# Attention with fp32r parts of q and k, two heads in separate halves of TensorE's rows

## The chip, the cores and the metric

The kernel runs on one core of a Trainium2 chip. The metric is the device time of one execution in microseconds; three executions of the kernel before took 3195.23, 3195.85 and 3199.91 us.

## What is computed

One transformer block on x of shape (8, 1024, 256), in fp32. The change touches the first half, a causal attention with 16 heads of 16 columns:

```python
qkv = layernorm(x) @ W_packed + b_packed           # (8, 1024, 768)
q, k, v = heads(split(qkv))                        # 16 heads of 16
scores = einsum('bhqd,bhkd->bhqk', q, k) / 4
probs = softmax(where(causal, scores, -inf))
attn = einsum('bhqk,bhkd->bhqd', probs, v)
x = x + layernorm(joined(attn) @ W_out + b_out)
```

The second half is a soft mixture of experts (dispatch, experts, combine), which the change leaves alone.

## The kernel before, in words

The program is a row of stages, each a block of five engine programs that are written out by hand and tied by semaphores; between stages all engines meet.

**Projection** (`project_qkv`). Sixteen units of 512 tokens. TensorE turns the normalised tokens, multiplies them with W for q and k (transposed, four tiles of 128 rows by 512 tokens) and for v. To keep fp32 accuracy with bf16 matmuls, q and k are stored in three bf16 parts: ScalarE writes the first (L353), VectorE subtracts it (L309) and rounds the rest to the second (L311), GpSimd makes the third (L269). SP stores them (L238) and v with a column of ones beside each head (L241).

**Attention** (`attend`). The work is cut into 32 quads: four heads of one batch. For each quad SP loads the parts so that a score is one matmul over six pairs of parts (`Q_PART`, `K_PART`, 96 rows) plus three rows that carry minus the maximum of each query (99 rows). There are two passes over the scores. In the first, `row_chunk` (L689) makes the scores of 128 queries against all earlier keys in `row_ps` (two buffers), adds the causal mask on the diagonal by one more matmul (L703), and VectorE reduces them to a maximum per query (L637). The maxima of a quad are split in three bf16 parts by `split_maxima` (L649), turned on TensorE (L712), copied to `shift_T` (L647) and loaded as the three extra rows (L546). In the second pass `scores` (L725) makes transposed scores, with keys in the partitions, in `col_ps` (three buffers); ScalarE exponentiates (L599), GpSimd masks the diagonal (L584), and `pv` (L744) multiplies with v and the ones, four heads in four quarters of TensorE's columns. ScalarE evacuates the sums (L607).

One TensorE program interleaves both passes: in the body of quad q it makes the scores and P times V of quad q and the row scores of quad q+2. `ORDER` lists the twelve blocks of 128 keys, P times V three blocks behind the scores. `paced_rows` says how many row chunks stand after each score matmul. Row scores of quads 0 and 1 stand ahead of the loop; the bodies of the last two quads have none. At the start VectorE fills the rows 96 to 127 of one k tile (L666) and ScalarE copies them to three more (L612).

**Close** (`close_attention`). SP reads back the denominators (L830), VectorE inverts them (L843), and for each unit of 512 tokens SP loads numerators (L875) and the inverses, spread over the rows of a head (L876); GpSimd multiplies (L908), TensorE applies `W_out`.

## Time and profile before

| what | us |
|---|---|
| three timed executions, median | 3195.85 |
| profiled execution, in all | 3191.3 |
| its span | 3189.5 |
| TensorE busy | 2930.0 |
| VectorE busy | 2261.5 |
| ScalarE busy | 1445.4 |
| GpSimd busy | 765.8 |

The profile is of one execution. Busy time is an average over stages with different limits, so the stages have to be read one by one. The projection lies from the start to about 205 us, the attention from 211 to 1287, the close to about 1560; the rest is dispatch, experts and combine. PE is TensorE, PEld its weight loads, DVE VectorE, ACT ScalarE, POOL GpSimd, SP the engine that issues the DMAs. A matmul's record is longer than the step to the next one, since matmuls are pipelined; an fp32 matmul leaves two records, a bf16 or fp32r one leaves one.

### The profile page before, as it was taken

Reading aid. Unit: us, or ns where it says so; the run is one execution under the profiler, and the core shown is the slowest. Engines: PE = TensorE matmul, PEld = TensorE weight load, DVE = VectorE, ACT = ScalarE, POOL = GpSimd, SP = SyncE. Lnnn points to the kernel's source line nnn. Section 1 sums busy time; section 2 is a strip of 40 time slices with the busy share of each in tenths; the row PEclk is TensorE's granted clock in tenths of the full one; section 3 lists DMA queues with packets and bytes.
Section 4 is the critical chain, followed back from the end, with each engine's and each line's share of the span. In section 5 each row is a group of like instructions: output and inputs, shape, how many; then the busy total and the mean of one; then the engine's idle time right before and its main releaser. Section 6 shows DMA issues by size and latency. Waiting matters only on the chain. (4 is left out here: it accounts for less than half of the span.)

```text
span 3189.5 us, 57742 instructions
## 1 busy us (share of the span) xinstructions
PE 2930.0 (92%) x20896; PEld 2052.0 (64%) x20896; DVE 2261.5 (71%) x3172; ACT 1445.4 (45%) x2420; POOL 765.8 (24%) x833
## 2 busy tenths in 40 slices
PE   8969999999999998599699999999999995999998
PEld 4633333333333333255488888888888885999998
DVE  7977776777767774288678887788887883555554
ACT  4534766767667677000122233232332322565564
POOL 4530212121212122244222222222222220010111
PEclk9977999999999999565799999999999998999999
DMA  6783545454536360466534433344333344555663
GB/s 211 267 220 64 90 78 91 77 91 79 90 68 100 69 101 21 148 193 183 178 75 121 94 92 89 87 98 111 93 88 86 87 120 155 210 201 203 211 212 107
DMA packets 364918, 395.53 MB, mean 124 GB/s; under 512 B 19537, under 2 KB 316882, under 8 KB 354258
## 3 DMA queue, kind: packets, MB, share of 16 engines
q1 hardware_dynamic: 364754, 393.15, 48.5%
q8 instruction: 126, 2.06, 0.3%
q14 instruction: 38, 0.31, 0.0%
HBM read 224.01 MB, written 168.30 MB: 123 GB/s over the span
## 5 line engine op out<-in xcount | busy, mean ns | idle before, releaser
L637 DVE TENSOR_REDUCE att_mx<-att_row_ps 128x1 f32<-128x1024 f32 (+7 forms) x768 | 710.6, 955 | 280.3 <-PE att_row_ps L703 268.2
L599 ACT ACTIVATE att_probs<-att_col_ps 128x512 f32<-128x512 f32 (+3 forms) x1536 | 675.2, 492 | 352.1 <-PE att_col_ps L725 339.9
L1231 PE MATMUL disp_ring<-moe_phi,moe_xfT 128*128 (+1 forms) x4096 | 487.5, 278 | 31.8 <-ACT disp_kept L1194 27.0
L1231 PEld LDWEIGHTS disp_ring<-moe_phi,moe_xfT 128*128 128x128 f32 x4096 | 480.7, 194 | 51.2 <-ACT disp_kept L1194 35.0
L700 PE MATMUL att_row_ps<-att_k,att_q 96*128 96x512 bf16 (+3 forms) x1536 | 459.9, 343 | 54.1 <-DMA att_k<-parts 25.1
L725 PE MATMUL att_col_ps<-att_q,att_k 99*128 99x512 bf16 (+3 forms) x1536 | 455.9, 336 | 40.7 <-ACT att_probs L599 20.5
L1218 POOL TENSOR_TENSOR disp_probs<-disp_probs,disp_inverse 128x1024 f32<-128x1024 f32 x128 | 301.1, 2352 | 797.4 <-DVE disp_inverse L1147 797.4
L1245 PE MATMUL disp_slots_ps<-disp_xf,disp_probs 128*128 128x256 f32 x2048 | 466.6, 381 | 5.9 <-POOL disp_probs L1218 5.9
L1199 ACT ACTIVATE disp_probs<-disp_probs 128x1024 f32<-128x1024 f32 x128 | 135.3, 1057 | 741.9 <-DVE disp_probs L1131 741.9
L1245 PEld LDWEIGHTS disp_slots_ps<-disp_xf,disp_probs 128*128 128x128 f32 x2048 | 381.8, 191 | 54.1 <-POOL disp_probs L1218 6.9
L725 PEld LDWEIGHTS att_col_ps<-att_q,att_k 99*128 99x128 bf16 x1536 | 142.6, 98 | 359.3 <-issue 250.0
L744 PE MATMUL att_o_ps<-att_probs,att_v 128*32 128x512 f32 (+3 forms) x3072 | 332.9, 506 | 0.0
L1586 PE MATMUL comb_o_ps<-comb_y_hi,comb_hi 128*128 128x256 f32 x1024 | 301.1, 294 | 15.6 <-DVE comb_lo L1518 11.1
L1518 DVE TENSOR_TENSOR comb_lo<-comb_turned,comb_hi 128x1024 fp32r<-128x1024 f32 x128 | 156.6, 1224 | 215.3 <-ACT comb_hi L1448 215.3
L1586 PE MATMUL comb_o_ps<-comb_y_lo,comb_hi 128*128 128x256 f32 x1024 | 290.7, 284 | 0.0
L1586 PE MATMUL comb_o_ps<-comb_y_hi,comb_lo 128*128 128x256 f32 x1024 | 290.2, 283 | 0.0
L583 POOL TENSOR_TENSOR att_gate<-att_gate 1x1 f32<-1x1 f32 x256 | 46.9, 183 | 878.5 <-ACT att_probs L599 878.5
L700 PEld LDWEIGHTS att_row_ps<-att_k,att_q 96*128 96x128 bf16 x1536 | 146.7, 99 | 171.2 <-DVE att_mx L637 90.6
L1142 DVE TENSOR_REDUCE disp_total<-disp_probs 128x128 f32<-128x1024 f32 x128 | 248.2, 1939 | 0.3 <-issue 0.3
L1125 DVE TENSOR_REDUCE disp_batch_max<-disp_ring 128x128 f32<-128x1024 f32 x128 | 156.6, 1224 | 103.5 <-PE disp_ring L1231 103.5
L703 PE MATMUL att_row_ps<-att_maskb,all_identb 128*128 128x128 bf16 x1024 | 225.0, 226 | 0.0
L1586 PEld LDWEIGHTS comb_o_ps<-comb_y_hi,comb_hi 128*128 128x128 f32 x1024 | 196.8, 192 | 16.2 <-DVE comb_lo L1518 11.5
(114 smaller groups left out, 3856.1 us busy)
## 6 DMA issues: line engine op xcount, KB each, us to landing
logits<-disp_kept SPq DMA_DIRECT2D x128, 512.0 KB, 5.1
comb_rows<-logits SPq DMA_DIRECT2D x64, 1024.0 KB, 5.2
parts<-qkv_parts SPq DMA_DIRECT2D x64, 384.0 KB, 2.8
att_q<-parts SPq DMA_DIRECT2D x192, 128.0 KB, 5.0
att_k<-parts SPq DMA_DIRECT2D x192, 128.0 KB, 7.6
v_ones<-qkv_v_ones SPq DMA_DIRECT2D x16, 1024.0 KB, 5.5
att_v<-v_ones SPq DMA_DIRECT2D x32, 512.0 KB, 10.3
att_T<-att_o_sb SPq DMA_DIRECT2D x32, 512.0 KB, 3.2
```

The source lines that it names most:

```text
L599: ins = act.activation(probs[i][:, h, 0:width], col_ps[slot][:, 0:width], ACT.Exp, scale=float(HD) ** -0.5)
L637: ins = dve.tensor_reduce(dst, src, AX.X, ALU.max)
L700: ins = pe.matmul(dst, q_rows[g][0:SCORE_ROWS, h, qt * P:(qt + 1) * P], k_rows[g][0:SCORE_ROWS, h, k0:k0 + width], start=True, stop=True)
L703: ins = pe.matmul(row_ps[slot][:, bank, width - P:width], identb[:, :], maskb[:, :], start=False, stop=True, skip_group_check=True)
L725: pe.matmul(col_ps[slot][:, 0:width], k_rows[g][0:SCORE_ROWS + SHIFT_ROWS, h, kt * P:(kt + 1) * P], q_rows[g][0:SCORE_ROWS + SHIFT_ROWS, h ...
L744: ins = pe.matmul(o_ps[h * HPAD:(h + 1) * HPAD, first:HALF], v_ones[g][:, kt, h * HPAD:(h + 1) * HPAD], probs[i][:, h, 0:width], start=(kt ...
L1125: step.done(dve.tensor_reduce(batch_max[:, :], ring[slot][:, :, :].rearrange("p b n -> p n b"), AX.X, ALU.max))
L1142: step.done(dve.tensor_reduce(total[:, :], buf(t).rearrange("p b n -> p n b"), AX.X, ALU.add))
L1218: pool.tensor_tensor(probs[t % NPROB][:, :, :], probs[t % NPROB][:, :, :], inverse[t % 2][:, :].unsqueeze(1).to_broadcast([P, B, P]), ALU. ...
L1231: ins = pe.matmul(ring[slot][:, b, :], xfT[:, e, b * S + t * P:b * S + (t + 1) * P], phi_sb[:, e, bass.ds(c * P, P)], start=(e == 0), stop ...
L1245: ins = pe.matmul(slots_ps[:, b, :], probs[t % NPROB][:, b, :], xf[:, b * MT + t, :], start=(t == 0 and b % 2 == 0), stop=(t == MT - 1), s ...
L1586: ins = pe.matmul(o_ps[t % 2][:, 0:E], p[s][:, c, :], q[k][:, at, :], start=(at == 0 and p is hi and q is y_hi), stop=(at == CHUNKS - 1 an ...
```

## The change

q and k are kept in two parts of fp32r (a 4-byte kind), so a score needs three pairs of parts: 48 rows, or 51 with the three rows of the maximum. Two heads lie in one tile, one in the partitions from 0, one from 64. Row scores are made in groups of two heads and at most 512 keys; each head writes its own bank, and one reduction serves both. For queries from 512 on the keys come in two groups, and one more maximum joins them (`mx_far`). The mask takes four matmuls of 64 rows for two heads. v keeps one column group of ones for two heads. Where the denominators lie changes with that, so the close stage loads each half of its rows apart. All k tiles get their ones from VectorE, ahead of the first load.

```diff
-Q_PART = (0, 0, 1, 1, 0, 2)
-K_PART = (0, 1, 0, 1, 2, 0)
+PARTS = 2
+Q_PART = (0, 0, 1)
+K_PART = (0, 1, 0)
+BAND = P // 2
...
-                        dve.tensor_tensor(rest[c][:, :], qk[c][:, :], parts[k][c][:, 0, :], ALU.subtract).then_inc(rest_ready, 1)
-                        dve.wait_ge(rest_ready, ONE + QKT * u + c + 1)
-                        dve.tensor_copy(parts[k][c][:, 1, :], rest[c][:, :]).then_inc(part1_ready, 1)
+                        dve.tensor_tensor(parts[k][c][:, 1, :], qk[c][:, :], parts[k][c][:, 0, :].bitcast(F32),
+                                          ALU.subtract).then_inc(part1_ready, 1)
...
-        q_rows = [sb(f"q{g}", [P, QUAD, S], BF16) for g in range(NQUAD)]
-        k_rows = [sb(f"k{g}", [P, QUAD, S], BF16) for g in range(NQUAD)]
+        q_rows = [sb(f"q{g}", [P, PAIRS, S], F32R) for g in range(NQUAD)]
+        k_rows = [sb(f"k{g}", [P, PAIRS, S], F32R) for g in range(NQUAD)]
...
-        groups = [(qt, (h,)) for qt in reversed(range(HALF // P, QT)) for h in range(QUAD)]
-        groups += [(qt, (h, h + 1)) for qt in reversed(range(HALF // P)) for h in range(0, QUAD, 2)]
+        groups = [(qt, pair, c) for qt in reversed(range(QT)) for pair in range(PAIRS) for c in reversed(range(qt // NEAR + 1))]
...
-                    at += block_columns(k)[2]
+                    at += block_columns(k)[2] + P
                     marks.append(at)
-                at += QUAD * block_columns(kv)[2]
-            columns = [(qt + 1) * P * len(heads) + 64 for qt, heads in groups]
+            columns = [2 * group_columns(gi) + P for gi in range(NG)]
...
-                            sp.dma_start(rows[i * HD:(i + 1) * HD, :, :],
-                                         src.rearrange("(h r) n -> r h n", r=HD)).then_inc(loaded[g], 16)
+                            for ab in range(2):
+                                sp.dma_start(rows[ab * BAND + i * HD:ab * BAND + (i + 1) * HD, :, :].bitcast(F32),
+                                             src.rearrange("(h a r) n -> a r h n", a=2, r=HD)[ab]).then_inc(loaded[g], 16)
...
+                sp.wait_ge(ones_ready, ONE + ONES)
                 for g in range(3):
                     load(g, g, 0, used=False)
...
-                act.wait_ge(ones_ready, ONE + 2)
-                for g in range(1, NQUAD):
-                    act.activation(ones_rows(g), ones_rows(0), ACT.Copy).then_inc(ones_copied, 1)
...
-                    ins = dve.tensor_reduce(dst, src, AX.X, ALU.max)
+                    far = qt >= NEAR and c == 0
+                    dst = mx_far[:, :, pair, qt - NEAR] if far else mx[:, :, pair, qt]
+                    ins = dve.tensor_reduce(dst, row_ps[slot][:, :, 0:group_columns(gi)], AX.X, ALU.max)
...
+                    step.done(dve.tensor_tensor(mx[:, :, :, NEAR:QT], mx[:, :, :, NEAR:QT], mx_far[:, :, :, :], ALU.max))
...
-                dve.memset(ones_rows(0), TWO_ONES).then_inc(ones_ready, 1)
+                for g in range(NQUAD):
+                    for ab in range(2):
+                        dve.memset(k_rows[g][ab * BAND + BAND // 2:(ab + 1) * BAND, :, :].bitcast(F32), 1.0).then_inc(ones_ready, 1)
...
+                def row_group(q, g, gi):
+                    qt, pair, c = groups[gi]
+                    slot, width = gi % 2, group_columns(gi)
+
+                    pe.wait_ge(row_used[slot], ONE + use(q, gi))
+                    diagonal = c == qt // NEAR
+                    for ab in range(2):
+                        ins = pe.matmul(row_ps[slot][:, ab, 0:width],
+                                        band(q_rows[g], ab, SCORE_ROWS, pair, slice(qt * P, (qt + 1) * P)),
+                                        band(k_rows[g], ab, SCORE_ROWS, pair, slice(c * HALF, c * HALF + width)), start=True, stop=True)
                     if diagonal:
+                        for j in range(2):
+                            for ab in range(2):
+                                half = slice(ab * BAND, (ab + 1) * BAND)
+                                ins = pe.matmul(row_ps[slot][:, ab, width - P:width], pick[half, j, :], maskb[half, j, :],
+                                                start=False, stop=True, skip_group_check=True)
...
-                    pe.matmul(col_ps[slot][:, 0:width], k_rows[g][0:SCORE_ROWS + SHIFT_ROWS, h, kt * P:(kt + 1) * P],
-                              q_rows[g][0:SCORE_ROWS + SHIFT_ROWS, h, q0:q0 + width], start=True, stop=True
+                    pair, ab = h // 2, h % 2
+                    pe.matmul(col_ps[slot][:, 0:width],
+                              band(k_rows[g], ab, SCORE_ROWS + SHIFT_ROWS, pair, slice(kt * P, (kt + 1) * P)),
+                              band(q_rows[g], ab, SCORE_ROWS + SHIFT_ROWS, pair, slice(q0, q0 + width)), start=True, stop=True
                               ).then_inc(col_ready[slot], 1)
...
-                        sp.dma_start(num[k][:, t, :], rows[t, :, 0:HD, :]).then_inc(in_ready[k], 16)
-                        sp.dma_start(inv[k][:, t, :], inverses[t].unsqueeze(1).to_broadcast([TB, HD, HALF])).then_inc(in_ready[k], 16)
+                        for a in range(2):
+                            sp.dma_start(num[k][of_parity(a), t, :], rows[t, :, 3 * a, :, :]).then_inc(in_ready[k], 16)
+                            sp.dma_start(inv[k][of_parity(a), t, :],
+                                         inverses[t, :, a].unsqueeze(1).to_broadcast([TB // 2, HD, HALF])).then_inc(in_ready[k], 16)
```

`band(rows, ab, count, pair, columns)` is the slice of a tile that starts at partition 64 times `ab`.

How the order moves is plainest on TensorE, in the first block of the body of a quad (att_col_ps are the scores, att_row_ps the row scores and masks, att_o_ps is P times V; ISA and REGISTER_ALU rows only set up a wait). Before:

```order
L725 MATMUL att_col_ps<-att_q,att_k 128x512
L697 ISA
L700 MATMUL att_row_ps<-att_k,att_q 128x512
L725 MATMUL att_col_ps<-att_q,att_k 128x512
L700 MATMUL att_row_ps<-att_k,att_q 128x512
L703 MATMUL att_row_ps<-att_maskb,all_identb 128x128
L725 MATMUL att_col_ps<-att_q,att_k 128x512
L724 REGISTER_ALU
L725 MATMUL att_col_ps<-att_q,att_k 128x512
L700 MATMUL att_row_ps<-att_k,att_q 128x512
L737 ISA
L744 MATMUL att_o_ps<-att_probs,att_v 32x512 x4
```

And now, in the same place, up to the first matmuls of the next block:

```order
L723 MATMUL att_col_ps<-att_q,att_k 128x512
L694 MATMUL att_row_ps<-att_k,att_q 128x512 x2
L701 MATMUL att_row_ps<-att_maskb,att_pick 128x128 x4
L723 MATMUL att_col_ps<-att_q,att_k 128x512 x2
L694 MATMUL att_row_ps<-att_k,att_q 128x512 x2
L723 MATMUL att_col_ps<-att_q,att_k 128x512
L743 MATMUL att_o_ps<-att_probs,att_v 32x512 x4
L723 MATMUL att_col_ps<-att_q,att_k 128x512
L694 MATMUL att_row_ps<-att_k,att_q 128x512 x2
L701 MATMUL att_row_ps<-att_maskb,att_pick 128x128 x4
```

Row matmuls now come two in a row, one for each half, with four masks behind them; the four scores of a block are still mostly apart.

The second place is VectorE at the start of attention. Before:

```order
L666 MEMSET att_k 32x2048
L637 TENSOR_REDUCE att_mx<-att_row_ps 128x1 x16
L637 TENSOR_REDUCE att_mx<-att_row_ps 128x2 x8
L656 TENSOR_SCALAR att_shift<-att_mx 128x32
L657 TENSOR_SCALAR att_neg<-att_mx 128x32
```

And now, from the fills on (the two kinds of reduction alternate up to the sixteenth):

```order
L664 MEMSET att_k 32x2048 x8
L631 TENSOR_REDUCE att_mx<-att_row_ps 128x2
L631 TENSOR_REDUCE att_mx_far<-att_row_ps 128x2
L631 TENSOR_REDUCE att_mx<-att_row_ps 128x2
L631 TENSOR_REDUCE att_mx_far<-att_row_ps 128x2
```

Their end, and the chain that follows:

```order
L631 TENSOR_REDUCE att_mx_far<-att_row_ps 128x2
L631 TENSOR_REDUCE att_mx<-att_row_ps 128x2 x8
L649 TENSOR_TENSOR att_mx<-att_mx,att_mx_far 128x4x4
L652 TENSOR_SCALAR att_shift<-att_mx 128x2x16
L653 TENSOR_SCALAR att_neg<-att_mx 128x32
```

There are eight fills where there was one, still 24 reductions, and one more step in the chain.

## Rows read from the trace of the kernel before

**Rows 1.** Stretches: length, busy PE, PEld, DVE, ACT, POOL, clock, DMA share, GB/s.

```profile
100.00:200.00 100.00, 99.25 (x349) 60.47 (x347) 96.94 (x217) 55.21 (x88) 54.47 (x44) 1.00 0.78 267
...
250.00:260.00 10.00, 8.55 (x27) 2.58 (x25) 9.40 (x15) 0.00 (x0) 0.00 (x0) 0.50 0.30 56
...
280.00:290.00 10.00, 9.83 (x43) 2.82 (x43) 3.81 (x4) 6.61 (x13) 0.77 (x2) 0.72 0.00 0
...
303.00:333.00 30.00, 28.75 (x218) 11.47 (x215) 22.38 (x30) 21.41 (x49) 5.77 (x16) 1.00 0.53 90
...
1370.00:1380.00 10.00, 10.00 (x25) 6.25 (x25) 8.03 (x28) 1.09 (x2) 3.66 (x3) 0.50 0.78 226
```

**Rows 2.** ScalarE in order of time, evacuations of attention: start, length, instruction.

```profile
303.21 0.60 ACT L607 ACTIVATE att_o_sb<-att_o_ps 128x512 f32<-128x512 f32 x1
...
333.93 0.60 ACT L607 ACTIVATE att_o_sb<-att_o_ps 128x512 f32<-128x512 f32 x1
...
1238.95 0.60 ACT L607 ACTIVATE att_o_sb<-att_o_ps 128x512 f32<-128x512 f32 x1 [0.21 <-PE att_o_ps L744]
```

**Rows 3.** TensorE in order of time, inside the body of one quad.

```profile
701.26 1.06 PE L744 MATMUL att_o_ps<-att_probs,att_v 128*32 128x512 f32 x8
702.26 0.39 PE L725 MATMUL att_col_ps<-att_q,att_k 99*128 99x512 bf16 x1
702.48 0.38 PE L700 MATMUL att_row_ps<-att_k,att_q 96*128 96x512 bf16 x1
702.70 0.22 PE L703 MATMUL att_row_ps<-att_maskb,all_identb 128*128 128x128 bf16 x1
702.76 0.38 PE L700 MATMUL att_row_ps<-att_k,att_q 96*128 96x512 bf16 x1
...
719.08 0.43 PE L744 MATMUL att_o_ps<-att_probs,att_v 128*32 128x128 f32 x8
719.44 0.23 PE L725 MATMUL att_col_ps<-att_q,att_k 99*128 99x128 bf16 x1
```

**Rows 4.** TensorE in order of time, the combine stage, matmuls of fp32r operands.

```profile
2902.70 0.28 PE L1586 MATMUL comb_o_ps<-comb_y_hi,comb_lo 128*128 128x256 f32 x1
2902.82 1.03 PE L1572 MATMUL comb_turned<-all_ident,comb_rows 128*128 128x128 f32 x8
2903.61 0.36 PE L1586 MATMUL comb_o_ps<-comb_y_hi,comb_hi 128*128 128x256 f32 x1
```

**Rows 5.** TensorE and SP's queue in order of time, the projection and its end.

```profile
143.19 7.03 PE L380 MATMUL qkv_qk_ps<-qkv_xnT,qkv_w 128*128 128x512 f32 x16
...
154.38 7.03 PE L380 MATMUL qkv_qk_ps<-qkv_xnT,qkv_w 128*128 128x512 f32 x16
...
196.35 3.62 PE L390 MATMUL qkv_v_ps<-qkv_w,qkv_xnT 128*128 128x256 f32 x16
...
203.04 0.48 SPq L241 DMA_DIRECT2D v_ones<-qkv_v_ones  x1
```

**Rows 6.** Groups by shape, the reductions: busy us, mean ns, idle before and releaser.

```profile
L637 DVE TENSOR_REDUCE att_mx<-att_row_ps 128x2 f32<-128x1024 f32 x64 | 78.0, 1221 | 4.3 <-PE att_row_ps L703 0.7
...
L637 DVE TENSOR_REDUCE att_mx<-att_row_ps 128x2 f32<-128x512 f32 x64 | 41.5, 688 | 8.8 <-PE att_row_ps L703 8.8
...
L637 DVE TENSOR_REDUCE att_mx<-att_row_ps 128x2 f32<-128x256 f32 x64 | 25.9, 426 | 4.3 <-PE att_row_ps L703 0.7
```

**Rows 7.** All engines in order of time, the start of attention.

```profile
211.05 2.70 SPq L538 DMA_DIRECT2D att_q<-parts  x6
...
211.55 1.76 DVE L666 MEMSET att_k<- 32x2048 f32 x1 [8.86 <-PEq L65]
...
225.10 1.01 PE L700 MATMUL att_row_ps<-att_k,att_q 96*128 96x512 bf16 x2 [25.13 <-DMA att_k<-parts]
```

**Rows 8.** All engines in order of time, the start of the close stage.

```profile
1308.37 0.60 SPq L876 DMA_DIRECT2D close_inv<-inverse  x1
...
1317.04 2.34 POOL L908 TENSOR_TENSOR close_num<-close_num,close_inv 128x1024 f32<-128x1024 f32 x1 [23.80 <-DMA close_inv<-inverse]
```

More of the change, by code:

```diff
@@ L93, in flat, with load_constants @@
     return ap.rearrange("p a b -> p (a b)")
-def load_constants(nc, place, ident, identb, mask):
+def load_constants(nc, place, ident, identb):
     made = place.sem("made")
@@ L444, in attend, with group_columns @@
         TURNED = (slice(0, SHIFT_ROWS * QUAD * QT), 1, slice(HALF - P // 2, HALF))
[L445 removed]
+        def group_columns(gi):
+            qt, _, c = groups[gi]
+            return min(HALF, (qt + 1) * P - c * HALF)
+        assert TURN_AT % 2 == 0 and group_columns(TURN_AT) <= HALF - P // 2
         blocks = [(1, kt) for kt in range(KT)] + [(0, kt) for kt in range(KT // 2)]
@@ L492, in attend @@
         MASKED = [masked_before(NB + i) for i in range(NPROB)]
-        def chunks_of(g):
-            qt, heads = groups[g]
-            n = (qt + 1) * P
-            if len(heads) == 2:
-                return [(heads[i], i, 0, n, i == 1) for i in range(2)]
-            return [(heads[0], 0, 0, HALF, False), (heads[0], 1, HALF, n - HALF, True)]
         def use(q, gi):
@@ L517, in quad_loop, with band @@
                 body(B - 1, g, g < NQUAD - 2, g < NQUAD - 3)
-        TWO_ONES = 1 + 0x3F80 / 2 ** 23
-        def ones_rows(g):
-            return k_rows[g][SCORE_ROWS:P, :, :].rearrange("p h n -> p (h n)").bitcast(F32)
+        def band(rows, ab, count, pair, columns):
+            return rows[ab * BAND:ab * BAND + count, pair, columns]
         place.start_sems()
@@ L1614, in block_kernel @@
         identb = place.sb("identb", [P, P], BF16)
-        with Place(nc, "mask") as m:
-            mask = m.sb("mask", [P, P])
-            load_constants(nc, place, ident, identb, mask)
-            project_qkv(nc, x, w_packed, b_packed, ident, parts, v_ones)
-            attend(nc, parts, v_ones, identb, mask, att_T)
+        load_constants(nc, place, ident, identb)
+        project_qkv(nc, x, w_packed, b_packed, ident, parts, v_ones)
+        attend(nc, parts, v_ones, identb, att_T)
         row_max = place.sb("row_max", [P, S // P, B])
```

182 lines of the change are left out of this document (87 added, 95 removed).

## The prediction

> **What bounds the kernel now.** I read three views: the busy time by stretch (to see which engine fills each stage, and at what clock), the order in time of one piece of the attention, and the groups by shape, for the price of one instruction.
>
> The stretches [rows 1] show three regimes. In the projection (100 to 200) TensorE is busy 99.25 of 100 us. At the start of attention (250 to 260) it runs at 0.50 of its clock and VectorE is the fuller engine. In the attention proper (303 to 333) TensorE is busy 28.75 of 30 us at full clock, VectorE 22.38, ScalarE 21.41. A busy TensorE proves little, since records overlap, so I add up what one quad (four heads of one batch) must stream.
>
> Evacuations of the output mark the quads [rows 2]: from 303.21 to 333.93 is one quad, 30.7 us. The last quad that is worked beside row scores ends at 1238.95; by the loops, 30 of 32 quads have this full mixture.
>
> Starts of neighbours in time [rows 3] give TensorE's steps: a score or row matmul of 512 columns 0.22 us, the 128-column mask 0.06, a P times V of four heads 1.00 at 512 and 0.36 at 128 columns. Widths between are taken on the line: 0.17 and 0.12 for 384 and 256 columns, 0.79 and 0.57 for P times V. A quad has twelve blocks, of widths 512 six times and 384, 256 and 128 twice each, so its 48 score matmuls take 24x0.22 + 8x0.17 + 8x0.12 + 8x0.06 = 8.1 us. The 48 row matmuls have the same widths: 8.1. The 32 masks take 1.9, P times V 6x1.00 + 2x(0.79 + 0.57 + 0.36) = 9.4. **TensorE's demand is 27.5 us.** VectorE's is 22.4 x 30.7/30 = 22.9, about 24.1 if the gaps in its chain of small steps are put at 1.2 (an estimate); ScalarE's 21.9. So TensorE bounds the quad, and 30.7 - 27.5 = 3.2 us are waits between engines that share two row buffers and three score buffers.
>
> **The change, part by part.** *Scores.* Before, bf16 in 96 or 99 rows; now fp32r in 48 or 51 rows of one half. The combine stage already runs fp32r: its 256-column matmul at 2902.70 is followed 0.12 us later, as bf16 at that width, and eight 128x128 transposes of fp32 take from 2902.82 to 2903.61, 0.10 each [rows 4]. So 512, 384 and 256 columns keep their price; 128 columns I put at 0.12 instead of 0.06, since no fp32 step in these rows is shorter than 0.10. Score matmuls have row matmuls between them in the order, so I give them no pairing: 24x0.22 + 8x0.17 + 16x0.12 = 8.6 us.
>
> *Row scores and masks.* The two heads of a group now come back to back in the two halves. If the halves run side by side, 24 pairs cost 12x0.22 + 4x0.17 + 8x0.12 = 4.3 us instead of 8.1. If not, 24x0.22 + 8x0.17 + 16x0.12 = 8.6. The masks become 64 matmuls: 1.9 us paired, 3.8 unpaired. No matmul of before uses row halves. The nearest row is P times V, whose four heads use column quarters: at 512 columns four fp32 heads take 1.00 us [rows 3] where one by one, at the projection's 0.43 us per record (16 records in 7.03) [rows 5], they would take 3.4. Parts of the array do run side by side there, so I take the pairing as given and keep the other end for the range. The Trainium skill ("TensorE: Matmul & The Clock Gate", measured speedup under packing) gives 3.07 times for four row quarters, not four; an estimate with two halves at 1.54 would make rows and masks 8.1 us and TensorE 26.1.
>
> P times V stays at 9.4 (its weights are 32 columns as before). TensorE's demand: 8.6 + 4.3 + 1.9 + 9.4 = **24.2 us**, against 27.5.
>
> *Maxima.* VectorE still has 24 reductions over the same 18432 columns. By their prices [rows 6] they are now 12 of 1024 (1.221), four of 768 (0.957, between its neighbours), four of 512 (0.688), four of 256 (0.426): 22.9 us, as before. One small maximum joins the chain (about 0.2). VectorE's demand is 24.3, and it is now level with TensorE; ScalarE keeps 21.9.
>
> So the highest demand falls from 27.5 to 24.3. I let the 3.2 us of waits stand: **27.5 us a quad, 3.2 less, times 30 quads: -96 us.** Bounds: 24.3 (no waits at all, -192) and what TensorE would need without pairing (the first rival). The two last quads make no row scores and keep their time. The two at the start are VectorE's, at 0.50 clock, and unchanged.
>
> *Start of attention.* Now eight fills of 32x2048 on VectorE stand before the first load: 8 x 1.76 = 14.1 us. Before, the loads were issued at 211.05, beside the single fill from 211.55, and TensorE began at 225.10 when they had landed [rows 7]. Loads now start at 225.6: +14.6 us on the path, since nothing else can run. The loads have half as many descriptors of twice the length; if that speeds their 14 us, up to 5 come back.
>
> *Projection.* A unit takes 11.2 us of TensorE (143.19 to 154.38) and ends at 199.97; the last store is issued 3.1 us later, at 203.04 [rows 5]. The bf16 cast on VectorE and the subtraction on GpSimd go; both ran beside TensorE. What comes back is the tail (about 2 us), a store of v of 768 KB in place of 1024 (about 1 of the 8 us from its issue to the next stage's first load [rows 5, 7]), and, as an estimate, 2 us of waits on VectorE. Together -5, between 0 and -8. A unit moves 3.33 MB instead of 3.07; the DMA share of 0.78 [rows 1] grows to 0.84 at the same speed, still under full.
>
> *Close.* Eight loads instead of four stand before the first unit's products: SP took about 0.6 us for one, and GpSimd waited for the last until 1317.04 [rows 8]: +2.4 us. Three more weight loads issue under the reciprocal. Later units are loaded three ahead: 0, at worst +10.
>
> **Sum** against the profiled execution (3189.5 span, 3191.3 in all, 4.5 under the median of 3195.85, or 0.14%): -96 + 14.6 - 5 + 2.4 = -84, so 3107 us.
>
> **Rivals.** *The halves don't run side by side* (the change doesn't do what it says): scores 8.6, rows 8.6, masks 3.8, P times V 9.4: 30.4 us, with 3.2 of waits 33.6 a quad, +2.9 x 30 = +87. With the other terms (+12) it gives 3290: slower. It decides when rows and masks together cost over 27.5 - 8.6 - 9.4 = 9.5 us, against 6.2 paired and 12.4 alone. For it: no row shows row halves. Against: P times V.
>
> *Weight loads bound the pairs.* If the loads of the two halves go one by one, at 0.12 us for fp32r and 0.06 for a mask, no pair is under 0.24: rows 24x0.24 = 5.8, masks 3.8, TensorE 27.6 us, all the gain of streaming gone: 30.8 a quad, 3206 us. For it: in the combine stage 256 columns and 0.12 are just what a load allows; against: at 512 columns a pair needs only 0.22 anyway, and half hidden loads leave 3160. The Trainium skill speaks for it (same page, weight-path performance modes): fast weight load is not for FP32, and a load takes its columns over 1.2 GHz, an estimate of 107 ns for 128.
>
> *The clock stays low.* TensorE was at 0.50 (1.2 GHz) while its row matmuls waited for VectorE, rose to 0.72 once scores and P times V joined (280 to 290, busy 9.83), and was at 0.50 again in the close stage though its records fill 10.00 of 10 us [rows 1]. Now a score uses half the rows and TensorE has more slack, and no row shows what the clock does then. At 1.2 GHz its demand is 2 x (24.2 - 1.8) + 1.8 = 46.6 us (1.8 for twelve fixed gaps of 0.15): in a third of the quads that is 10 x 22.3 on 3107, some 3330; in all of them far more.
>
> *The waits shrink.* With TensorE no longer the highest and orders matched to VectorE, waits of 1 us leave 25.3 a quad: -162, so 3041. Against: three engines nearly level block each other more, not less.
>
> **How the numbers follow.** Forecast 0.55; waits shrink 0.12; weight loads 0.14 (nearly half of it at 3160, faster); halves one by one 0.10; low clock 0.07; no change by two effects that cancel 0.02. Within 0.2%, about what a measurement of this kernel can tell, I put 0.05. Faster is then 0.55 + 0.12 + 0.06 = 0.73, slower 0.22. The likeliest case by itself spans 3050 to 3160. The range takes in the shrunken waits and the halves one by one, from 3035 to 3290; outside it lie the low clock and the edges, some 0.16.
>
> **What would show it.** Right: two row matmuls of a pair start within a few hundredths of a us, evacuations of a quad 27 to 28 us apart, VectorE over 85% busy in the body at clock 1.00, first row matmul near 235 us. Wrong: the second of a pair starts 0.22 after the first; pairs 0.24 apart whatever their width; a granted clock under 0.9 in the body; TensorE starting attention before 230.

## The result, and the profile after

The changed kernel takes 3214.18 us (median of four runs, 3211.76 to 3220.78) where the kernel before takes 3195.54 (four runs beside them, 3193.92 to 3199.91): a ratio of 1.0059, with a 95% interval of 1.0041 to 1.0077. It is slower, by 0.6%; 3107 was forecast. The profiled execution of the changed kernel has a span of 3209.7 us, 20.2 more than the 3189.5 of before.

ScalarE in order of time, evacuations of attention in the changed kernel (start, length, instruction):

```profile
325.24 0.60 ACT L607 ACTIVATE att_o_sb<-att_o_ps 128x512 f32<-128x512 f32 x1
...
1112.76 0.60 ACT L607 ACTIVATE att_o_sb<-att_o_ps 128x512 f32<-128x512 f32 x1 [0.27 <-PE att_o_ps L743]
...
1142.12 0.60 ACT L607 ACTIVATE att_o_sb<-att_o_ps 128x512 f32<-128x512 f32 x1 [0.27 <-PE att_o_ps L743]
...
1211.07 0.60 ACT L607 ACTIVATE att_o_sb<-att_o_ps 128x512 f32<-128x512 f32 x1
...
1253.50 0.60 ACT L607 ACTIVATE att_o_sb<-att_o_ps 128x512 f32<-128x512 f32 x1
...
1286.80 0.60 ACT L607 ACTIVATE att_o_sb<-att_o_ps 128x512 f32<-128x512 f32 x1 [4.12 <-PE att_o_ps L743]
```

They answer to [rows 2]. A plain quad (one at clock 1.00 that is not the return of the loop over batches) falls from 30.73 to 29.33 us; 1112.76 to 1142.12 is one. The six quads at a return fall from 36.4 to 34.1 us on average. And yet the last evacuation stands at 1286.80, where it stood at 1286.83 before. What the quads gain is lost on both sides of them:

| stage, us | before | after | difference | forecast |
|---|---|---|---|---|
| to the second evacuation of the first quad | 313.86 | 325.24 | +11.4 | +9.6 |
| the next 29 quads | 925.1 | 885.8 | -39.3 | -96 (for 30) |
| the last two quads | 47.9 | 75.7 | +27.8 | 0 |
| close, to the last sum with x | 252.1 | 269.8 | +17.7 | +2.4 |
| the rest | 1650.6 | 1653.1 | +2.5 | 0 |

TensorE in the last two quads, which make no row scores (start:end, length, busy and records, clock, DMA share, GB/s). First before, then the changed kernel:

```profile
1238.95:1266.79 27.84, 23.16 (x147) 0.94 0.06 21
1266.79:1286.83 20.04, 16.72 (x131) 1.00 0.07 27
```

```profile
1211.07:1253.50 42.43, 37.30 (x147) 0.50 0.04 14
1253.50:1286.80 33.30, 30.49 (x132) 0.50 0.04 16
```

The same number of matmuls, now at 1.2 GHz (0.50); before, the clock was at 2.4 GHz for nearly all of the two quads (0.94 and 1.00). A stretch of the changed kernel, columns as in [rows 1]:

```profile
1112.00:1142.00 30.00, 28.78 (x274) 14.44 (x271) 23.66 (x33) 21.63 (x52) 6.21 (x17) 1.00 0.52 86
```

In the body of a quad TensorE is as busy as before (28.78 of 30 us, 28.75 in [rows 1]) although it streams less; records overlap, so their sum does not measure the stream. TensorE in order of time, inside quads of the changed kernel, beside [rows 3]:

```profile
727.91 0.50 PE L694 MATMUL att_row_ps<-att_k,att_q 48*128 48x512 f32 x2
728.26 0.40 PE L723 MATMUL att_col_ps<-att_q,att_k 51*128 51x512 f32 x1
...
730.73 0.40 PE L694 MATMUL att_row_ps<-att_k,att_q 48*128 48x512 f32 x2
730.96 0.33 PE L723 MATMUL att_col_ps<-att_q,att_k 51*128 51x384 f32 x1
...
750.58 0.49 PE L723 MATMUL att_col_ps<-att_q,att_k 51*128 51x512 f32 x1
750.58 0.38 PE L694 MATMUL att_row_ps<-att_k,att_q 48*128 48x256 f32 x1
...
750.91 0.28 PE L694 MATMUL att_row_ps<-att_k,att_q 48*128 48x256 f32 x1
...
752.71 0.33 PE L694 MATMUL att_row_ps<-att_k,att_q 48*128 48x128 f32 x2
752.87 0.29 PE L701 MATMUL att_row_ps<-att_maskb,att_pick 64*128 64x128 bf16 x4
```

The halves do work side by side, but not always as pairs of row matmuls. The two row matmuls from 727.91 are done together in 0.50 us and the next step starts 0.34 after them, those from 730.73 make way after 0.23; one alone took 0.22 before. At 750.58 the first row matmul of a pair runs beside the score ahead of it, in the other half, and its partner starts only at 750.91. Of some 550 pairs in the body whose two records are there, at clock 1.00, about 220 start within 0.02 us of each other; in about 215 others the first runs beside the score ahead.

Waits from 320 to 1210 (who waited for whom: us in total, times, longest), before and then in the changed kernel:

```profile
ACT att_probs L599 <- PE att_col_ps L725: 254.8, 439, 3.5
DVE att_mx L637 <- PE att_row_ps L703: 229.4, 313, 4.4
...
PEld att_row_ps L700 <- DVE att_mx L637: 63.4, 117, 0.8
PEld att_col_ps L725 <- ACT att_probs L599: 37.3, 88, 0.6
```

```profile
ACT att_probs L599 <- PE att_col_ps L723: 255.6, 356, 3.6
...
DVE att_mx L631 <- PE att_row_ps L701: 164.5, 157, 3.6
PEld att_col_ps L723 <- ACT att_probs L599: 120.9, 256, 0.8
...
PEld att_row_ps L694 <- DVE att_mx L631: 20.4, 59, 0.5
```

TensorE's wait for a score buffer that ScalarE still holds has trebled (37.3 to 120.9 us), while ScalarE waits as long as before for its scores. Its wait for a row buffer that VectorE holds has fallen, from 63.4 to 20.4 us.

The start of attention, all engines in order of time, beside [rows 7]:

```profile
204.86 1.76 DVE L664 MEMSET att_k<- 32x2048 f32 x1 [7.15 <-PEq L67]
...
220.58 1.76 DVE L664 MEMSET att_k<- 32x2048 f32 x1 [0.48 <-issue]
222.37 2.69 SPq L522 DMA_DIRECT2D att_q<-parts  x6
...
236.50 0.79 PE L694 MATMUL att_row_ps<-att_k,att_q 48*128 48x512 f32 x2 [39.59 <-DMA att_k<-parts]
```

SP's queue in the close stage of the changed kernel, one unit (start, length, instruction):

```profile
1399.13 1.32 SPq L880 DMA_DIRECT2D close_num<-att_T  x1
...
1407.08 1.26 SPq L886 DMA_DIRECT2D close_x<-in_L_attn_Q_dram  x1
1408.57 2.21 SPq L900 DMA_DIRECT2D x<-close_x  x1
1410.88 3.39 SPq L901 DMA_DIRECT2D xf<-close_xf  x1
1414.57 1.18 SPq L880 DMA_DIRECT2D close_num<-att_T  x1
```

SP issues without a pause and one store holds it for 3.39 us. A reason can be read in the DMA view of the same stage (40 slices of 1400 to 1500: tenths of the 16 engines, GB/s), before and then the changed kernel:

```profile
DMA  9496695951775950967969586258696287694195
GB/s 308 132 237 184 225 279 147 261 181 37 262 246 168 207 165 20 343 187 171 158 196 354 175 229 190 82 175 265 146 231 165 67 283 223 172 212 158 35 337 177
```

```profile
DMA  4223956223965224877224677222877223992222
GB/s 172 96 101 119 304 189 238 95 101 115 297 231 212 96 101 117 230 257 256 96 101 136 209 261 255 96 101 102 241 259 254 96 102 113 269 377 103 97 101 110
```

In 20 of the 40 slices only two or three tenths of the engines work (in 2 before), at 95 to 119 GB/s. Whether the queue stands behind them is tested below.

### The profile page after: what moved, and what is told of

Same layout as the page of the kernel before. It is cut to its first block and busy times, and to the rows that moved or that the text cites. A ratio compares the mean times of both kernels' runs of the same rounds, so it can differ in the third digit from the quotient of the medians.

```text
span 3209.7 us, 59867 instructions
## 1 busy us (share of the span) xinstructions
PE 2918.6 (91%) x21920; PEld 2144.1 (67%) x21920; DVE 2197.2 (68%) x3147; ACT 1412.2 (44%) x2417; POOL 688.0 (21%) x778
## 5 line engine op out<-in xcount | busy, mean ns | idle before, releaser
L599 ACT ACTIVATE att_probs<-att_col_ps 128x512 f32<-128x512 f32 (+3 forms) x1536 | 646.5, 494 | 398.0 <-PE att_col_ps L723 391.5
L723 PE MATMUL att_col_ps<-att_q,att_k 51*128 51x512 f32 (+3 forms) x1536 | 526.7, 440 | 56.1 <-ACT att_probs L599 36.1
L631 DVE TENSOR_REDUCE att_mx<-att_row_ps 128x2 f32<-128x1024 f32 (+3 forms) x512 | 412.3, 822 | 208.8 <-PE att_row_ps L701 193.0
L723 PEld LDWEIGHTS att_col_ps<-att_q,att_k 51*128 51x128 f32 x1536 | 249.4, 196 | 399.3 <-issue 252.0
L694 PE MATMUL att_row_ps<-att_k,att_q 48*128 48x512 f32 (+3 forms) x1536 | 401.0, 409 | 59.9 <-DMA att_k<-parts 39.6
L743 PE MATMUL att_o_ps<-att_probs,att_v 128*32 128x512 f32 (+3 forms) x3072 | 351.9, 533 | 0.0
L631 DVE TENSOR_REDUCE att_mx_far<-att_row_ps 128x2 f32<-128x1024 f32 x256 | 312.2, 1220 | 35.6 <-PE att_row_ps L694 35.5
L694 PEld LDWEIGHTS att_row_ps<-att_k,att_q 48*128 48x128 f32 x1536 | 196.6, 196 | 96.0 <-issue 40.0
```

The source lines that it names most:

```text
L599: ins = act.activation(probs[i][:, h, 0:width], col_ps[slot][:, 0:width], ACT.Exp, scale=float(HD) ** -0.5)
L631: ins = dve.tensor_reduce(dst, row_ps[slot][:, :, 0:group_columns(gi)], AX.X, ALU.max)
L694: ins = pe.matmul(row_ps[slot][:, ab, 0:width], band(q_rows[g], ab, SCORE_ROWS, pair, slice(qt * P, (qt + 1) * P)), band(k_rows[g], ab, SC ...
L723: pe.matmul(col_ps[slot][:, 0:width], band(k_rows[g], ab, SCORE_ROWS + SHIFT_ROWS, pair, slice(kt * P, (kt + 1) * P)), band(q_rows[g], ab, ...
L743: ins = pe.matmul(o_ps[h * HPAD:(h + 1) * HPAD, first:HALF], v_ones[g][:, kt, (h // 2 * 3 + h % 2) * HD:(h // 2 * 3 + h % 2 + 2) * HD], pr ...
```

## The experiments

Where an engine's work is cut, the text says which part of the computation is left out. A time without a ratio is that of one execution, with 3193 to 3195 us of the kernel before beside it. Executions of one version can lie 28 us apart (the version of three edits below), so a single time is less sure than the stage that is read beside it.

**The close stage: which DMA engines a load uses.** Only the order of the dimensions changes, in the loads and in the output weights:

```diff
-rows = att_T[b, :, n].rearrange("o (t h q r) n -> (o t) h q r n", t=ET, q=4, r=HD)
+rows = att_T[b, :, n].rearrange("o (t h q r) n -> (o t) q r h n", t=ET, q=4, r=HD)
...
-sp.dma_start(num[k][of_parity(a), t, :], rows[t, :, 3 * a, :, :])
+sp.dma_start(num[k][of_parity(a), t, :], rows[t, 3 * a, :, :, :])
...
-    inverses[t, :, a].unsqueeze(1).to_broadcast([TB // 2, HD, HALF]))
+    inverses[t, :, a].unsqueeze(0).to_broadcast([HD, TB // 2, HALF]))
...
-rows = w_out.rearrange("(t h a r) n -> t a h r n", t=ET, a=2, r=HD)
+rows = w_out.rearrange("(t h a r) n -> t a r h n", t=ET, a=2, r=HD)
```

> The edit changes the close stage alone: the loads of numerators and inverses keep their number and bytes, but their outermost dimension is the 16 rows of a head instead of the 4 heads (the 64 partitions and the rows of the output weights are permuted alike). In the changed kernel a unit of this stage takes about 14.85 us (13.5 before) and the DMA view of 1400 to 1500 shows long slices at 95 to 102 GB/s. Theory A, the transfers of 64 partitions run on too few DMA engines: the unit falls to 13.5 us or below, the slices near 100 GB/s go, the stage gives back 16 us or more, the time falls to about 3195. Theory B, SP's queue is bound by the count of issues (11 a unit instead of 7): the count is the same, so the unit stays at 14.8 us and the time at 3214. The Trainium skill (DMA: Bandwidth & Descriptors, how many engines) speaks for A: a copy runs on the largest number up to 16 that divides the outermost dimension of both sides, so 4 here, 16 after the edit.

3190.93 us, 23 under the changed kernel; the close takes 246.2 us instead of 269.8 (1289.78 to 1535.98) and a unit 13.3 instead of 14.4 on average. The first product of the stage comes 26.4 us after the last evacuation instead of 36.1 (30.2 before). The same DMA view:

```profile
DMA  6667965409846419668496660786540985612986
GB/s 195 161 208 259 260 200 156 174 0 319 258 152 157 174 68 327 236 170 246 145 323 205 171 209 0 251 274 190 187 147 2 341 250 187 214 55 93 311 257 184
```

The plateaus near 100 GB/s are gone with the same eleven issues to a unit: theory A. SP's issues of the two stores fall from 2.24 and 2.72 us (medians) to 0.38 and 0.46, though the stores are the same: what held them was the loads ahead of them. The Trainium skill ("DMA: Bandwidth & Descriptors", in the section on why a DMA increments its semaphore by 16) says that a copy is split over the largest number up to 16 that divides the slowest dimension of both sides; the slices with two tenths of 16 engines busy agree with four heads as that dimension.

The kernel before, with its eight heads treated alike:

> The kernel before, with the rows of a head as the outermost dimension of the close loads (16) instead of its 8 heads. Theory A, the number of DMA engines of a load is what the close stage follows: 8 before, 4 in the changed kernel, 16 here; the unit falls from 13.45 us (14.4 in the changed kernel) to the 13.3 of the changed kernel with this edit, the first products come 2 to 4 us earlier, and the time falls by 4 to 10 us, to about 3189. Theory B, at 8 engines the loads were hidden already: no change, within 2 us of 3195.

Ratio 0.998 (0.997 to 0.9989). The unit hardly moves (13.45 to 13.42) and the close takes 249.2 us instead of 252.1. Both theories hold in part: eight heads outermost were enough for the units, not for the first loads, whose product comes 27.8 us after the last evacuation instead of 30.2. The time falls by 6 us; where the rest of that lies was not followed up.

**The last two quads: what holds the clock.**

```diff
+def scores(q, g, k, h, twin=False):
...
+    if twin:
+        pe.matmul(row_ps[1][:, 1 - ab, 0:width],
+                  band(k_rows[g], 1 - ab, SCORE_ROWS + SHIFT_ROWS, pair, slice(kt * P, (kt + 1) * P)),
+                  band(q_rows[g], 1 - ab, SCORE_ROWS + SHIFT_ROWS, pair, slice(q0, q0 + width)), start=True, stop=True)
...
+scores(q, g, k, h, not two)
```

> The edit adds a product in the last two quads: beside each score matmul the same product on the other half of the rows, into a bank that nobody reads. In the changed kernel these two quads take 75.7 us (47.9 before), with a granted clock of 0.50 from 1220 to 1280. Theory A, the clock falls because a score fills only half of the rows: with the twin it stays at 0.9 or above there, the two quads take 48 to 52 us, and the time falls by 24 to 28 us, to about 3188. Theory B, the clock falls for the waits of TensorE for ScalarE once the row scores are gone: the twin runs beside its score and changes neither the waits nor the clock; 75 us or more, time 3214 or above.

3195.11 us. TensorE in the two quads, columns as above:

```profile
1214.50:1245.55 31.05, 26.73 (x197) 0.89 0.05 20
1245.55:1267.20 21.65, 18.79 (x168) 1.00 0.06 25
```

Twice the score matmuls, and 23 us less. The waits are still there (18.79 us of 21.65 busy) and the clock is not lowered by them: theory A, so far, if a little short of its 48 to 52 us. The counter-test gives TensorE the same additional matmuls in the half that is full already (`ab` in place of `1 - ab`):

> As the twin in the last two quads, but the twin is the score itself a second time, on the same half of the rows, so that both stream one after the other and the other half stays as empty as it was. With the twin on the other half the clock was 0.89 to 1.00 from 1220 to 1270 and the two quads took 52.7 us. Theory A, the clock follows how much of the array is filled: it is 0.50 here for most of the two quads, 75 us or more. Theory B, any more work of TensorE keeps the clock: 0.9 or above, and 52 to 56 us.

```profile
1225.30:1261.37 36.07, 33.58 (x195) 0.79 0.05 17
1261.37:1297.49 36.12, 36.04 (x168) 0.50 0.04 15
```

In the last quad TensorE's records fill 36.04 of 36.12 us at a clock of 0.50, with as many matmuls as the other twin had at 1.00. What differs is the half in which the additional matmuls run, and not the time that matmuls are under way: theory A, in that quad. In the quad before it the clock is 0.79 and neither theory fits; the two together take 72.2 us, under the 75 of theory A. The same two quads where exponentials and maxima are nearly all left out in the changed kernel (a run of the section after next):

```profile
1084.40:1121.70 37.30, 35.30 (x147) 0.55 0.04 16
1121.70:1152.73 31.03, 30.32 (x132) 0.50 0.04 17
```

TensorE's weight loads wait 10.9 us for ScalarE there, less than the 12.9 of the version with twins, and the clock is low all the same; the kernel before with the same cut has 1.00 in both quads. That speaks against theory B too. It does not make a rule for the whole kernel: quads of the body whose row groups fill both halves ran at 0.50 as well, here one with two score buffers and one with another order of the row groups, both runs of sections below:

```profile
394.17:443.62 49.45, 48.50 (x257) 0.50 0.33 53
352.51:398.24 45.73, 45.17 (x259) 0.50 0.35 56
```

What lowers the clock there stays open.

**The start: fills ahead of the loads.**

```diff
-sp.wait_ge(ones_ready, ONE + ONES)
 for g in range(3):
-    load(g, g, 0, used=False)
+    load(g, g, 0, used=False, filled=2 * g + 2)
...
+if filled and base and i == 2:
+    sp.wait_ge(fills, ONE + filled)
```

> The edit lets the loads of q and of the first two parts of k start at once and lets only the load of the third part of k wait, for the two fills of its own quad instead of all eight. In the changed kernel the first row matmul starts at about 237, against 225.10 before. Theory A, the fills ahead of the loads are the whole loss: the first row matmul starts at 226 to 229 and the time falls by 8 to 11 us, to about 3204. Theory B, the loads themselves are slower in their new form: the first row matmul stays after 233 and the time falls by under 4 us.

The first row matmul starts at 222.67 instead of 236.50, 13.8 us earlier: theory A for the place. It starts right behind the last of the eight fills (222.57), for which TensorE still waits. The time is 3214.34, no gain, and the reason is not in the loads: the 29 quads take 900.5 us instead of 885.8. TensorE in the second, third and fourth quads:

```profile
317.02:350.94 33.92, 32.93 (x259) 0.81 0.47 76
350.94:381.65 30.71, 29.50 (x259) 0.94 0.52 84
381.65:415.85 34.20, 32.97 (x257) 0.81 0.44 76
```

The same quads cost 29.33 us at 1.00. Short stretches at 0.50 within the body took the gain back in this one execution. Where they fall differs from run to run, and in the profiled execution of the version of three edits below the earlier start is kept (885.9 us for the 29 quads). Whether the earlier start itself costs the clock was not tested.

**The quad: TensorE alone, and with one partner.** Exponentials or maxima or both work on 32 columns (the others are left out; where exponentials are cut, the buffers of the probabilities are filled once beforehand):

```diff
-ins = act.activation(probs[i][:, h, 0:width], col_ps[slot][:, 0:width], ACT.Exp, scale=float(HD) ** -0.5)
+ins = act.activation(probs[i][:, h, 0:32], col_ps[slot][:, 0:32], ACT.Exp, scale=float(HD) ** -0.5)
...
-ins = dve.tensor_reduce(dst, row_ps[slot][:, :, 0:group_columns(gi)], AX.X, ALU.max)
+ins = dve.tensor_reduce(dst, row_ps[slot][:, :, 0:32], AX.X, ALU.max)
```

> The edit leaves out most of the exponentials and of the maxima: each is taken over 32 columns alone, so that ScalarE and VectorE cost little and TensorE's stream is unchanged. In the changed kernel a quad takes 29.36 us in the middle of the attention. Theory A, TensorE's own demand is what I summed (24.2 us) and 5 us are waits for the other engines: a quad takes 24 to 25 us here. Theory B, TensorE's demand was summed too low (weight loads that stand free after each break, masks that don't pair): a quad takes 27.5 to 29.4 us here. Between the two, the part above 24.2 is TensorE's and the rest is waits.

> The kernel before, with the same cut as the run in which exponentials and maxima of the changed kernel take 32 columns alone (the others are left out). There a plain quad took 25.96 us, of 29.33 in the changed kernel. Theory A, I summed TensorE's demand of before rightly (27.5 us): a plain quad takes 27.3 to 27.7 us here, the waits between the engines are about 3.3 us in both kernels, and the small gain of a quad (30.73 to 29.33) is all that TensorE's own stream gained. Theory B, the demand of before was summed too high too: 26.0 to 26.5 us, TensorE's stream gained next to nothing and the waits shrank.

> The changed kernel with the maxima taken over 32 columns alone (the others are left out), the exponentials whole. Of a plain quad's 29.33 us TensorE needs 25.96 by itself. Theory A, the 3.4 us of waits come from VectorE, whose chain of maxima was summed at 24.3 us and which holds the two row buffers: a quad takes 26 to 27 us. Theory B, they come from ScalarE, which holds the three score buffers: 29 us or little less.

> The changed kernel with the exponentials taken over 32 columns alone (the others are left out), the maxima whole. Theory A (the waits come from VectorE and the row buffers): a plain quad stays at 28.5 to 29.3 us. Theory B (from ScalarE and the score buffers): 26 to 27.5 us. If this cut and the one of the maxima each give back about half, both share the wait.

> The kernel before with the maxima over 32 columns alone (the others are left out), the exponentials whole: what TensorE and ScalarE take together. In the changed kernel this pair costs 28.73 us a plain quad, 2.77 over TensorE alone. Theory A, the coupling to ScalarE is what grew, since TensorE now reaches its scores sooner than ScalarE frees the buffers: the pair costs at most 1 us over TensorE alone here, 28.9 to 29.9. Theory B, it was as large before: 31 us or more can't be (the whole takes 30.73), so 30.3 to 30.7, and the row buffers were the part that cost nothing.

> The kernel before with the exponentials over 32 columns alone (the others are left out), the maxima whole: what TensorE and VectorE take together. In the changed kernel this pair costs 28.15 us a plain quad, 2.19 over TensorE alone. Theory A, the coupling to VectorE grew too, since VectorE's work is unchanged and TensorE's stream is shorter: 29.0 to 29.9 us here, at most 1 over TensorE alone. Theory B, it was as large before: 30.3 to 30.7 us.

ScalarE's evacuations a quad apart, with both cut, in the changed kernel and then in the kernel before:

```profile
626.51 0.60 ACT L611 ACTIVATE att_o_sb<-att_o_ps 128x512 f32<-128x512 f32 x1 [0.38 <-PE att_o_ps L748]
...
652.49 0.60 ACT L611 ACTIVATE att_o_sb<-att_o_ps 128x512 f32<-128x512 f32 x1 [0.38 <-PE att_o_ps L748]
```

```profile
650.98 0.60 ACT L611 ACTIVATE att_o_sb<-att_o_ps 128x512 f32<-128x512 f32 x1 [0.54 <-PE att_o_ps L749]
...
679.88 0.60 ACT L611 ACTIVATE att_o_sb<-att_o_ps 128x512 f32<-128x512 f32 x1 [0.54 <-PE att_o_ps L749]
```

The other four are read in the same way:

| a plain quad, us | before | changed | difference |
|---|---|---|---|
| TensorE alone | 28.90 | 25.96 | -2.94 |
| TensorE with ScalarE (maxima cut) | 29.12 | 28.73 | -0.39 |
| TensorE with VectorE (exponentials cut) | 30.51 | 28.18 | -2.33 |
| all three | 30.73 | 29.33 | -1.40 |

TensorE alone fell by 2.94 us (an upper bound of its stream: its weight loads still wait 1.5 us for the short exponentials in the quad shown, 0.6 before). Beside ScalarE alone nearly nothing of that is left: that coupling cost 0.22 us and now costs 2.77. The coupling to VectorE went from 1.61 to 2.22. Of the expectations, theory B of the first (TensorE summed too low) holds half-way, 25.96 between 24.2 and 27.5; of the second neither fits, since TensorE alone needs 28.90, more than I had summed; the two cuts in the changed kernel give back 0.60 and 1.15 us of 3.37, so both share the wait and neither alone frees it; for the kernel before, theory A holds for ScalarE, and theory B for VectorE by its time, though that coupling grew by 0.6 us.

Then one score buffer fewer (`NCOL = 2` for 3), on top of the cut of the maxima:

> The changed kernel with the maxima over 32 columns alone (the others are left out) and two score buffers instead of three. With three, a plain quad takes 28.73 us, 2.77 over TensorE alone. Theory A, the buffers are what couples TensorE and ScalarE: with two the quad rises by 2 us or more, to 30.7 to 36. Theory B, the coupling lies elsewhere (the exponentials that P times V waits for): at most 29.5 us.

No quad of this run has the clock at 1.00. The best, with two buffers and then with three at nearly the same clock:

```profile
1079.77:1113.94 34.17, 31.15 (x259) 0.95 0.46 75
```

```profile
571.31:601.22 29.91, 28.85 (x259) 0.94 0.53 86
```

So a buffer fewer costs 4.3 us a quad at like clock (the 5.4 us over 28.73 hold some clock too): theory A. The number of buffers sets how tightly the two engines are coupled; that the 2.77 us with three are theirs follows from this and from the waits for score buffers above, and was not shown by itself. A fourth was not tried.

**The order of the row groups.** First the half that the score ahead leaves free goes first within a group (`for ab in (first, 1 - first)` with `first = 1 - h % 2`):

> The changed kernel, nothing left out: of the two row matmuls and masks of a group, the one in the half that the score just ahead does not use now goes first, so that neighbours in TensorE's order lie in opposite halves more often. Theory A, TensorE's stream sets a good part of the quad: its demand falls by up to 24 overlaps of 0.1 us, a plain quad takes 27.5 to 28.5 us and the time falls by 25 to 50 us. Theory B, the quad is set by the waits for the score and row buffers: 29.0 to 29.4 us, and the time stays within 10 us of 3214.

29.3 us a plain quad, 3218.63 us: theory B by its numbers. Whether this order shortens TensorE's own stream was not measured apart. Then three edits together (rows outermost, twins, fills apart), and on top of them four other places of the row groups:

> Three edits of this study together in the changed kernel: rows as the outermost dimension of the close loads (3190.9 alone), twins of the scores in the last two quads (3195.1 alone), loads that wait only for their own fills (3214.3 alone). Theory A, the two losses lie in stages of their own and add: 3214 less 23 less 19 gives 3172, and the earlier start takes up to 8 more where the clock does not take it back: 3162 to 3174, so 0.990 to 0.993 of the time before. Theory B, they hide each other: over 3185.

3169.62 us (3155.82 to 3184.04), ratio 0.9926 (0.9894 to 0.9957): faster than both kernels, than the one before by 0.7%. Against the changed kernel the profiled execution has its first row matmul 13.0 us earlier, its last two quads in 54.4 us instead of 75.7 and its close in 252.9 instead of 269.8. It is theory A, the losses add, though not whole: 13.0, 21.3 and 16.9 us, where alone they were 13.8, 23.0 and 23.6.

```diff
-PACE = paced_rows()
+PACE = [(n + 1) // 2 for n in range(NB * QUAD)]
```

> As the version with three edits, and the row groups stand evenly in TensorE's order: two of the 24 to each of the 12 blocks, instead of none beside the block of 128 columns and four in the last. Theory A, the waits between the engines (3.4 us of a plain quad) come from row groups that bunch where ScalarE and VectorE are both behind: a plain quad falls from 29.33 to 28.3 to 28.9 us, 12 us or more in all. Theory B, they come from three small sets of buffers among three nearly level engines, wherever the groups stand: 29.1 to 29.7 us, the time within 10 us of the version with three edits.

> The version with three edits, with the row groups placed in TensorE's order by the rule of the kernel before (the columns of P times V count too), which puts two instead of no groups beside the block of 128 columns and P times V of 512, and three instead of four into the last. Even placing cost 0.84 us a plain quad (30.17 against 29.33). Theory A, what costs is a group beside the blocks that have little for ScalarE to do: a plain quad takes 29.6 to 30.2 us and the time is 8 to 25 us over the version with three edits. Theory B, even placing cost by its places within the blocks: 29.2 to 29.4 us, the same time.

> The version with three edits, with two groups moved further away from the blocks of few score columns (2 2 2 1 0 3 3 2 0 3 2 4 to the twelve blocks, instead of 2 2 2 2 0 3 2 2 1 2 2 4). Theory A, a group costs most beside a block with little for ScalarE to do: a plain quad falls to 28.8 to 29.2 us and the time by 3 to 15 us. Theory B, the placing of the changed kernel is already at the point where VectorE's two buffers hold it: 29.3 to 29.9 us, no gain.

> The version with three edits, each block with as many row groups as in the changed kernel, but placed behind the second and the fourth score of the block instead of the first and the third, so that the scores of two heads, which lie in opposite halves, follow each other. Theory A, scores side by side shorten TensorE's stream and give ScalarE its scores earlier: a plain quad takes 28.2 to 29.1 us and the time falls by 5 to 35 us against the version with three edits. Theory B, the second score of a pair finds its buffer still held by ScalarE: 29.3 to 30.5 us, no gain; three other placings of the groups were all slower.

| place of the row groups | plain quad, us | ratio to before (95%) |
|---|---|---|
| as in the changed kernel | 29.33 | 0.9926 (0.9894 to 0.9957) |
| two to each block | 30.17 | 1.0019 (0.9999 to 1.004) |
| by the rule of before | 29.7 (two quads) | 1.0202 (1.0149 to 1.0254) |
| fewer yet beside few score columns | 30.37 | 1.0014 (0.9996 to 1.0032) |
| behind the second and fourth score | 30.06 | 1.0015 (0.9986 to 1.0044) |

Every other place costs a plain quad 0.4 to 1.05 us, in whichever direction. Theory A falls in three of the four; by the old rule the plain quad rises as its theory A said, but the time rises by 76 us or more (3245.23 us in its fastest execution), far more than it said, and moving groups in the opposite direction is no better, so its reason alone does not explain the order. Theory B holds for the last (30.06, no gain) and falls for the other three. What the old rule costs is clock: two of its 29 quads ran at 1.00, the others at 0.50 to 0.95, up to 45.7 us each, and the mean clock was 0.882, against 0.931 of the version with the three edits. Why the changed kernel's order is the best of the five stays open, and so does how an order lowers the clock; that the order can decide over more than the whole change did is shown.

## Why the prediction was wrong

**Right.** The halves work side by side, and TensorE alone needs 25.96 us and not 30.4, so the rival "one by one" is out. So is the one that weight loads bound the pairs, with 27.6: a pair of 128 columns makes way after 0.16 us (752.71 to 752.87), under its 0.24, and its 3206 us is near 3214 by accident. TensorE's gain in a quad was forecast as 27.5 less 24.2, 3.3 us, and is 2.94. That is partly luck: both sums were too low, by 1.4 and 1.8 us, and two errors of the second run against each other. I gave every row matmul its partner, which fewer than half of the pairs have, and the scores none, while many scores run beside a row matmul. Of the pairs of 512 columns that start together, half make way after 0.23 to 0.24 us, near the 0.22 that I took, and half after 0.33 to 0.35; why was not found. The Trainium skill's speedup for packed rows ("TensorE: Matmul & The Clock Gate", measured speedup) gave the estimate of 26.1 for TensorE; 25.96 looks like it, but set against a demand of before that measures 28.90 and not 27.5, the fall is twice what that estimate gives. The start of attention and the projection together were put at +9.6; the first row matmul is 11.4 later (236.50 against 225.10), and so is the first quad's second evacuation. Here too errors cancel: the eight fills take 17.5 us (204.86 to 222.35, 2.25 from one to the next) and not 14.1, and they begin 6.2 us before the 211.05 at which loads were issued before, where 5 was forecast. The loads take 14.1 us as before.

**Wrong, the step with the largest term:** "I let the 3.2 us of waits stand: 27.5 us a quad". They were 1.83 us over TensorE alone and became 3.37, and the gain of a quad is 1.40 instead of 3.2: over 29 quads -39 instead of -93. I had taken the period less a sum of steps for the waits, and a sum that is 1.4 too low makes waits 1.4 too large. More than that, I took the waits for a constant. They grew as TensorE's demand came down to that of its partners; of 2.94 us saved, 1.54 went into them, and by the cuts and the waits most of it at the three score buffers that TensorE shares with ScalarE. The sentence against the rival "the waits shrink", that three engines nearly level block each other more, was the right one, and I did not apply it to the forecast itself.

**Wrong, a cost put at nothing:** "The two last quads make no row scores and keep their time." They take 27.8 us more, at a clock of 0.50 instead of 0.94 and 1.00. The rival of the low clock had the right effect and the wrong place: a third of the quads instead of those two, where no row group fills the other half. Of the two reasons it gave, the runs speak for half of the rows in use and against more slack, in these two quads. The run with twins gives 23 of the 27.8 back, with its own clock at 0.89 in the first of the two; the rest was not resolved. Five other quads lost about 1.2 us each to short stretches at 0.50 as well.

**Wrong, a term mis-sized:** the close stage, "+2.4 us", later units "0, at worst +10". It is +17.7. The first product comes 5.9 us later, not 2.4, and the rest is lost in the later units. I counted the issues and their 0.6 us; what counted was that a load of 64 partitions with four heads outermost keeps only two or three tenths of the DMA engines at work.

The rest, +2.5 us in dispatch and combine, was not followed up. The time itself lies inside the range, on the side that had a chance of 0.22. That is luck: the range reached so far for halves that work one by one, which is not what happened.

## What to carry to other kernels

Price a faster engine with its partners: cut each partner's work in turn and see what the saving is worth beside it, before taking the old waits over into the sum. When an edit changes a layout, look at the outermost dimension of every transfer that reads it, and at how much of the array each remaining matmul fills in the stages where its neighbours are missing. Where several engines share a few buffers, the order of issue can be worth as much as the work that it orders.

## What was not expected of the hardware

- TensorE's clock stayed at 0.50 through 75 us in which its records fill 67.8 us of 75.7, and in the last quad of the counter-test with 36.04 of 36.12 us filled, while scores used 51 of 128 rows between the products of P and V; with the other half at work it was at 0.89 and 1.00 with less time filled (45.5 of 52.7).
- Two fp32r matmuls of 512 columns in opposite halves cost one step of 0.23 to 0.24 us in half of the cases and 0.33 to 0.35 in the others; a row matmul also ran beside a score (750.58), which the sum had not counted.
- Where loads with four pieces in the outermost dimension were under way, the slices moved 95 to 119 GB/s, and a store issued behind them held SP's queue for 3.39 us; with 16 pieces and the same bytes the close was 23.6 us shorter.
- A quad rose from 29.91 us at clock 0.94 to 34.17 at 0.95 with two score buffers instead of three.
